# LSTM over a Sinkhorn-scaled input: the cell kept in the gates tile, f c and i g as one multiplication

### What does this kernel compute?

```python
xz = jnp.einsum('ntd,dk->ntk', x, Wx) + b
c0 = jnp.zeros_like(h0)
def step(carry, xz_t):
    prev_h, prev_c = carry
    z = xz_t + prev_h @ Wh
    ai, af, ao, ag = jnp.split(z, 4, axis=1)
    i = jax.nn.sigmoid(ai)
    f = jax.nn.sigmoid(af)
    o = jax.nn.sigmoid(ao)
    g = jnp.tanh(ag)
    next_c = f * prev_c + i * g
    next_h = o * jnp.tanh(next_c)
    return ((next_h, next_c), next_h)
```

### What does the change do?

The tile `gates` has a fifth plane beside i, f, o and g, and the cell lives there. In `scale_cell` the planes (i, f) are multiplied by the planes (g, cell) in one instruction of 512 columns, where there were two of 256, and the instruction also waits for the cell of the step before. The first step of a pass, which reads `c_start`, keeps the two multiplications. In memory a partition's cell is now four pieces of 512 B, 2,560 B apart, where it was one of 2 KB, for the DMA that shifts it too.

```diff
-                gates = sb("gates", [P, HB, 4, P], F32, mem)
+                gates = sb("gates", [P, HB, 5, P], F32, mem)
                 h = sb("h", [P, HB, P], F32, mem)
-                cell = sb("cell", [P, HB, P], F32, mem)
+                cell = gates[:, :, 4, :]
...
-                                sp.dma_start(c_start[a + 1:a + CH, :, :].rearrange("p b j -> p (b j)"),
-                                             cell[a:a + CH - 1, :, :].rearrange("p b j -> p (b j)")).then_inc(ph.shifted, 16)
+                                sp.dma_start(c_start[a + 1:a + CH, :, :],
+                                             cell[a:a + CH - 1, :, :]).then_inc(ph.shifted, 16)
...
                         def scale_cell(ph, s, q, before):
                             dve.wait_ge(ph.gates_ready, 4 * s + 2 * q + 2)
+                            if before is cell:
+                                if not (isinstance(s, int) and s == 0):
+                                    dve.wait_ge(ph.cell_ready, 2 * s - 1 + q)
+                                dve.tensor_tensor(gates[:, pair(q), 0:2, :], gates[:, pair(q), 0:2, :], gates[:, pair(q), 3:5, :],
+                                                  ALU.mult).then_inc(ph.mult_ready, 2)
+                                return
                             dve.tensor_tensor(gates[:, pair(q), 1, :], gates[:, pair(q), 1, :], before[:, pair(q), :],
                                               ALU.mult).then_inc(ph.mult_ready, 1)
                             dve.tensor_tensor(gates[:, pair(q), 0, :], gates[:, pair(q), 0, :], gates[:, pair(q), 3, :],
                                               ALU.mult).then_inc(ph.mult_ready, 1)
```

More of the change, by code:

```diff
@@ L576, in _ @@
                                     a = b * CH
-                                    sp.dma_start(c_start[a + 1:a + CH, :, :].rearrange("p b j -> p (b j)"),
-                                                 cell[a:a + CH - 1, :, :].rearrange("p b j -> p (b j)")) \
+                                    sp.dma_start(c_start[a + 1:a + CH, :, :],
+                                                 cell[a:a + CH - 1, :, :]) \
                                         .then_inc(exact_shifted, 16)
@@ L930, in exact_step @@
                                 act.wait_ge(exact_cell, n + 1)
-                                nc.scalar.activation(gates[:, :, 3, :], cell[:], ACT.Tanh).then_inc(exact_squashed, 1)
+                                nc.scalar.activation(gates[:, :, 3, :], cell, ACT.Tanh).then_inc(exact_squashed, 1)
                             with act.Fori(0, CH) as p:
@@ L1269, in _ @@
                         steps(dve, 2, REDO, lambda s, i, j: third_step(s, i, j, True))
-                        for state, then in ((h, h_then), (cell, c_then)):
-                            if state is h:
+                        for state, then in ((h[:], h_then), (cell, c_then)):
+                            if then is h_then:
                                 dve.wait_ge(third.h_ready, 2 * REDO)
@@ L1274, in _ @@
                                 dve.wait_ge(third.cell_ready, 2 * REDO)
-                            dve.tensor_copy(then, state[:]).then_inc(then_kept, 1)
+                            dve.tensor_copy(then, state).then_inc(then_kept, 1)
                         for s in range(REDO, L):
@@ L1313, in _ @@
                         dve.wait_ge(then_kept, 2)
-                        for n, (state, then) in enumerate(((h, h_then), (cell, c_then))):
-                            dve.tensor_tensor(then, state[:], then, ALU.subtract).then_inc(moved, 1)
+                        for n, (state, then) in enumerate(((h[:], h_then), (cell, c_then))):
+                            dve.tensor_tensor(then, state, then, ALU.subtract).then_inc(moved, 1)
                             dve.wait_ge(moved, 2 * n + 1)
@@ L1367, in exact_step @@
                                 dve.wait_ge(exact_mult, 6 * n + 6)
-                                dve.tensor_tensor(cell[:], gates[:, :, 1, :], gates[:, :, 0, :], ALU.add).then_inc(exact_cell, 1)
+                                dve.tensor_tensor(cell, gates[:, :, 1, :], gates[:, :, 0, :], ALU.add).then_inc(exact_cell, 1)
                                 dve.wait_ge(exact_squashed, n + 1)
```

### What did one profiled run look like?

How to read it: one execution, slowest core, us unless ns; L and a number is a source line. 1 busy time by engine, 2 the same in 40 slices (tenths; PEclk the granted TensorE clock), 3 DMA queues, 4 the chain that set the end, 5 groups by cost and what they waited for, 6 DMA issues and landing times.

```text
span 1496.5 us, 32808 instructions
## 1 busy us (share of the span) xinstructions
PE 1416.6 (95%) x11689; PEld 972.3 (65%) x11689; DVE 967.8 (65%) x2417; ACT 611.7 (41%) x1657; POOL 242.5 (16%) x368
## 2 busy tenths in 40 slices
PE   3699999999869999999999999999999999999997
PEld 3644444444357777777888888888877777655554
DVE  7866666666657777776555555443467777665666
ACT  7810101010235555555433343343345555554554
POOL 0011111111122223110122221101011111111111
PEclk8799999999989999999999999999999999999999
DMA  5021111111488888887777777765579998677774
GB/s 239 1 87 49 50 48 50 48 51 48 158 340 302 309 303 300 308 300 280 287 284 266 281 281 266 281 226 208 199 266 309 324 314 285 227 251 243 255 246 154
DMA packets 96516, 326.33 MB, mean 218 GB/s; under 512 B 10974, under 2 KB 10982, under 8 KB 73312
## 3 DMA queue, kind: packets, MB, share of 16 engines
q1 hardware_dynamic: 94896, 315.93, 58.8%
q10 hardware_dynamic: 1584, 9.96, 1.6%
HBM read 175.66 MB, written 149.42 MB: 217 GB/s over the span
## 4 chain that ended last, share of the span: by engine, by line
PE 79%; DVE 11%; ACT 4%; issue 2%; DMA 2%; SPq 0%; POOL 0%; ACTq 0%; DVEq 0%; POOLq 0%
PE z L1501 25%; PE z L1426 11%; PE z L1438 11%; PE z L1489 8%; PE z L1490 8%; PE z L1484 6%; DVE gates L1125 3%; PE p_b L1478 2%; DVE gates L1127 2%; PE p_s L1478 2%; PE z L1580 2%; DVE h L1137 2%; PE z L1633 1%; PE z L1497 1%; DVE w_raw L1120 1%
## 5 line engine op out<-in xcount | busy, mean ns | idle before, releaser
L1501 PE MATMUL z<-weights,ht 128*128 128x512 f32 x1808 | 468.3, 402 | 3.8 <-DVE weights L1087 2.1
L1501 PEld LDWEIGHTS z<-weights,ht 128*128 128x128 f32 x1808 | 323.0, 188 | 103.0 <-DVE ht L1144 24.2
L804 ACT ACTIVATE gates<-z_old 128x384 f32<-128x384 f32 x282 | 146.1, 518 | 264.5 <-DVE z_old L1109 208.1
L1489 PE MATMUL z<-lows,xt 128*128 128x512 f32 x512 | 205.6, 402 | 0.0
L1490 PE MATMUL z<-weights,xt 128*128 128x512 f32 x512 | 200.2, 391 | 0.0
L1109 DVE TENSOR_TENSOR z_old<-z,z_old 128x512 f32<-128x512 f32 x128 | 81.7, 685 | 141.5 <-PE z L1501 141.2
L1426 PE MATMUL z<-k_part,u_parts 128*3 128x512 bf16 x2976 | 169.5, 379 | 1.7 <-ACT turned L747 1.7
L1438 PE MATMUL z<-turned,v_parts 128*3 128x512 bf16 x2976 | 169.2, 379 | 0.0
L673 POOL TENSOR_TENSOR g_new<-g_old,ht 128x512 f32<-128x512 f32 x48 | 62.3, 1299 | 441.1 <-PE z L1501 441.1
L822 ACT ACTIVATE gates<-cell 128x256 f32<-128x256 f32 x228 | 95.5, 419 | 90.5 <-DVE cell L1132 90.4
L1484 PE MATMUL z<-weights,xt 128*128 128x512 f32 x496 | 127.6, 400 | 4.5 <-DVE z_old L1096 4.5
(11 more groups left out here) (154 smaller groups left out, 1807.3 us busy)
## 6 DMA issues: line engine op xcount, KB each, us to landing
z_old<-z_scratch SPq DMA_DIRECT2D x82, 1024.0 KB, 4.8
z_scratch<-z_old SPq DMA_DIRECT2D x64, 1024.0 KB, 3.9
g_old<-g_scratch SPq DMA_DIRECT2D x82, 256.0 KB, 3.0
z_scratch<-w_raw SPq DMA_DIRECT2D x18, 1024.0 KB, 11.8
xt_scratch<-xt SPq DMA_DIRECT2D x32, 512.0 KB, 3.0
g_scratch<-g_new SPq DMA_DIRECT2D x50, 256.0 KB, 2.1
turned<-in_x_dram SPq DMA_DIRECT2D x8, 1024.0 KB, 11.8
e_step<-in_x_dram SPq DMA_DIRECT2D x32, 256.0 KB, 2.8
```

The source lines that it names most:

```text
L804: nc.scalar.activation(gates[:, b, 0:3, :], opened[:, 0:3, :], ACT.Sigmoid)
L1489: pe.matmul(z[:, b, :], xt_hi[:, j, k, :], columns(wx_lo, k, b), start=(k == 0), stop=False)
L1501: last = pe.matmul(z[:, b, :], ht[:, j, 2 * q + k, :], columns(wh_hi, 2 * q + k, b), start=(starts and q + k == 0), stop=(q + k == 2))
```

### How fast was the old version?

| | before |
|---|---|
| executions, us | 1499.66, 1496.20, 1496.36 |
| median, us | 1496.36 |
| profiled execution, us | 1498.28 |
| its span, us | 1496.5 |
| mean granted TensorE clock | 0.984 |

### What did the forecast say?

TensorE was taken to bound the first two passes, VectorE's cell chain to set the pace where TensorE idles later. 3.4 + 2.9 - 1.3 = 5.0 us gain gave about 1491.5 us, range 1487.5 to 1496.8.

### What happened to the run time?

| | before | after |
|---|---|---|
| median of 20 executions each, us | 1498.16 | 1494.46 |
| profiled span, us | 1496.5 | 1493.5 |
| granted clock | 0.984 | 0.984 |

What follows compares the result with a forecast made beforehand.

Steps and rivals of the forecast that it cites:

- the cost of the second wait: In front of each merged instruction: an always satisfied wait, handled on the path after the gates' wait, 0.05 us a step, 1.3 us.
- No gain in the first and second pass: In the first and second pass TensorE hardly idles, so less VectorE work brings nothing there.
- slices with 9 tenths: Profile slices showing TensorE at 9 tenths throughout the first and second pass, given as the reason for no gain there.
- 24 x 0.14 = 3.4 us: First 24 steps of the third pass: both halves' multiplications precede the first h in VectorE's busy queue, 0.14 us a step.
- 0.11 us a step, 2.9 us: Last 8 steps of the third pass and 18 of `again`: gain expected from merging, before the second wait's cost.
- The shift of the cell in pieces of 512 B lands in time: The cell's shift, now in 512 B pieces, should land in time; the unfavourable case had each start delayed by 1 us.

### Why was the prediction right, and which term was off?

The change made the kernel 0.24% faster (ratio 0.9976, 0.9970 to 0.9983; 1498.16 to 1494.46 us), where 0.33% had been forecast. The main cause is the first 24 steps of the third pass: there VectorE's queue is full between the last add and h, the two merged multiplications bring h 0.14 us earlier, and TensorE was waiting for just that. Its matmuls' wait for h fell from 0.20 to 0.06 us in most of these steps. The steps took 199.17 us before and 195.87 after, 3.30 us less. With the merged form in these 24 steps alone the kernel took the same time as with the whole change (ratio 0.9978, 0.9967 to 0.9988). The direction, the place of the gain and the mechanism were right; the sum was too high by 2.0 us, most of it in one term, the cost of the second wait.

- *No gain in the first and second pass, where TensorE hardly idles.* Right: the second took 393.32 us before and 393.35 after, and the steps of the first 8.61 us both times. The reason given, slices with 9 tenths, does not show it, as the later passes have the same digit. The waits do: in the first 24 steps of the second pass TensorE's matmuls never waited for h, and its weight loads did so for 0.21 us in most steps before and 0.07 us after, without the steps becoming shorter.
- *A merged multiplication ends 0.07 us sooner than the pair and frees VectorE 0.07 us sooner; 24 x 0.14 = 3.4 us, less than TensorE's idle time of 0.26 us a step.* Right, with 3.30 us, though part of that is scatter. The first step of a pass keeps its two multiplications, so 23 steps could gain; and in one step of the trace before, VectorE sat idle for 0.24 us ahead of h with nothing seen to hold it, and that step was about 0.35 us longer than its neighbours. Traces with and without the merged form have such a step. Without it about 2.9 us are left, 0.13 us a step. The 0.26 us is a mean that holds one wait of 1.2 us; most waits were 0.20 us, still more than the 0.14 gained. The instruction of 512 columns took 690 ns where one of 256 took 423. This is a fixed part of 156 ns and 1.04 ns a column. The Trainium skill (VectorE: DVE Perf Modes, the section on the TRN2 errata) has (N + 151) / 0.96 ns for a float32 tensor_tensor add; by this formula two additions of these sizes would take 691 and 424 ns, an estimate, and this case's multiplications agree.
- *0.11 us a step, 2.9 us, in the last 8 steps of the third pass and in the pass `again`, before the wait's cost.* Somewhat too high. The gain shows only when the merged instruction carries its one wait itself and raises its semaphore by 1: then those stretches take 58.39 and 124.15 us where the kernel before took 59.14 and 125.70, a gain of 2.3 us. That is 0.10 us in each of the 24 merged steps measured; 26 had been counted, but the first of `again` is not merged, and the last lies outside the measured stretch.
- *Against it 0.05 us a step, 1.3 us, for the second wait.* This is the term that failed; the 0.05 us had been worked out from no row. The change's synchronization cost 2.6 us in these stretches (58.81 and 126.37 us against 58.39 and 124.15), twice the estimate, and more than the merging gave there: `again` became 0.67 us slower than before. The estimate saw one cost and there were two. The additional wait for the cell, its value formed from a loop register behind the wait for the gates, is worth 1.07 us of `again` when it is taken away from the merged form, and 1.39 us when it is put on the two multiplications; where the value is a constant it costs nothing. The other cost was not foreseen: the merged instruction raises its semaphore by 2, and with that step its wait is no longer part of the instruction but a separate one ahead of it. This delays its start by 0.07 us, another 1.15 us of `again` and 0.55 us of the last 8 steps.
- *The shift of the cell in pieces of 512 B lands in time.* Nearly right: the first steps of the third pass and of `again` took 8.32 and 8.52 us, and 8.31 and 8.51 before. The first step of the second pass took 11.13 us where it took 10.90 before; in the other kernels with the cell in the gates tile it took 10.93 to 11.08. What part of the 0.23 us is the shift's and what part is scatter is not shown.

Put together from the traces: 3.3 + 2.3 - 2.6 = 3.0 us, the difference of the two profiled spans, against the forecast 3.4 + 2.9 - 1.3 = 5.0. The forecast time of 1491.5 us lay 3.0 us too low; 1.8 us of that is its starting point, the 1496.36 us of three executions where twenty have 1498.16. The outcome that was held the likeliest, more than 0.3% faster at a chance of 0.50, did not come; it was the next one, within 0.3%.

That more waits than one appear as instructions of their own is what the Trainium skill says, too (Perfetto Trace Analysis, Identifying Dependency Chains: instructions that wait on several engines may have EventSemaphore instructions inserted ahead of them). The traces here agree: with the additional wait put on the two multiplications, whose semaphore is raised by 1, the line of that wait has 136 such instructions, 21 ns each. The 220 of the change do not show it by themselves, as its step of 2 splits off even a single wait.

### What carries over to other kernels?

Merging two short instructions saves less than their fixed part: of the 156 ns of a multiplication only 0.07 us was won, as two neighbours of 0.42 us started 0.33 us apart and so hid the rest. The saving only counts where the bottleneck waits for that engine's last result; ask step by step which wait ends last. On a path that is woken by another engine, look at the instruction's synchronization as closely as at its length: one wait and a semaphore step of 1 kept the start at 0.03 us behind the release, and the additions of this change took back more than the merging gave. A wait that is always satisfied belongs out of the program if another wait already implies it; where its value comes from a loop register it can also go ahead of the wait that ends last.

### What did the runs show of the hardware?

- A VectorE multiplication that raises its semaphore by 2 had its single wait as a separate EVENT_SEMAPHORE instruction (224 at that line, against 4 with a step of 1), and started 0.10 us after the other engine's end, against 0.03.
- A second wait against a loop register's value, handled behind the first, made that 0.13 us with steps of 1 and 0.20 with steps of 2; against a constant it added nothing (0.03 and 0.09). Ahead of the first wait it added nothing in the loop (0.10 with a step of 2); with constants that order had 0.13.
- None of this shows where the queue is full: in the first 24 steps of the third pass all merged kernels took 195.87 to 196.33 us, with and without the additional wait and with either step of the semaphore.
